# Graph kernel: mixes inside the counting, weighing and ordering products, and segment flags spread by matmuls with ones

## What was changed

`over_columns` is written out in full instead of looping over its middle part, and it can call something after each eight columns. One mix runs between the count of "D" and the weighing, two run inside the weighing and four inside each of the two ordering products; the distribution of the mixes over the tiles is adjusted so that their number stays the same. The flags no longer go through DRAM: each sorted id is compared with its neighbour (moved over by a product with a shifted identity), the result is transposed, laid out as a block diagonal, and spread to all partitions by products with ones, through four PSUM banks, from which VectorE copies it.

```diff
-MIX_D, MIX_S, MIX_PLACE = 5, 10, 12
-TILES_BY = {"D": 34, "S": 42, "ids": 48}
+MIX_EARLY, MIX_D, MIX_S, MIX_PLACE, MIX_ORDER = 4, 6, 10, 12, 4
+TILES_BY = {"D": 34, "S": 42, "ids": 48, "flags": 50, "runs": 54}
 WIDE = S_TILES * 128 + 4
 
 
-def over_columns(pe, product):
-
-
-    for t in range(8):
-        product(t, t == 0, False)
-    with pe.Fori(1, ET // 8 - 1) as i:
-        for m in range(8):
-            product(8 * i + m, False, False)
-    for t in range(ET - 8, ET):
-        last = product(t, False, t == ET - 1)
+def over_columns(product, between=None):
+
+    for t in range(ET):
+        last = product(t, t == 0, t == ET - 1)
+        if between and t % 8 == 7 and t < ET - 1:
+            between(t // 8)
     return last
...
-    seg_dram = {d: nc.dram_tensor(f"prep_ids_{d}", [tag[d].tiles * 128 + 1], F32).ap() for d in "DS"}
...
+        to_prev = sb("to_prev", [128, 128])
+        to_last = sb("to_last", [128, 128])
+        ones_bf = sb("ones_bf", [S_TILES, 128], BF16)
+        follows = {d: sb(f"follows_{d}", [128, tag[d].tiles]) for d in "DS"}
...
-        ids_f = {d: key_bc[d][:, :].bitcast(F32) for d in "DS"}
+        spread_out = {d: key_bc[d][0:tag[d].tiles, :].bitcast(BF16)[:, 0:tag[d].tiles * 128]
+                      .rearrange("p (t l) -> p t l", l=128) for d in "DS"}
...
+            beside = MIX_ORDER * sum(c + 1 >= TILES_BY[d] for d in "DS")
+            rest = 2 * CHUNKS - MIX_PLACE - ET // 2 - 2 * MIX_ORDER
+            return MIX_PLACE + ET // 2 + (c + 1 - ET // 2) * rest // (NODE_STEPS - ET // 2) + beside
+
+
+        RAW, COUNT_D, WEIGHED, COUNT_S, PREFIX, SHIFTED, ORDER_D, ORDER_S, NEIGHBOURS, TURNED = range(1, 11)
+
+        FLAG_PARTS = [(d, at, min(512, tag[d].tiles * 128 - at)) for d in "DS" for at in range(0, tag[d].tiles * 128, 512)]
+        FLAG_BANKS = [ps_look["D"], ps_look["S"], ps_sort, ps_tot]
...
-            for shift, by in ((to_next, -1.0), (to_first, 127.0), (up_16, -16.0), (down_112, 112.0)):
+            for shift, by in ((to_next, -1.0), (to_first, 127.0), (up_16, -16.0), (down_112, 112.0),
+                              (to_prev, 1.0), (to_last, -127.0)):
...
-            dve.wait_ge(pe_steps, TURNED)
-            link(nc.vector.tensor_copy(idsT["D"][0:D_TILES, :], ps_run[0:D_TILES, 0:128]))
-            mark["transposed"] = link(nc.vector.tensor_copy(idsT["S"][:, :], ps_run[0:S_TILES, 128:256]))
+            dve.wait_ge(pe_steps, NEIGHBOURS)
+            for d, at in (("D", 128), ("S", 256)):
+                count = tag[d].tiles
+                mark["follows"] = link(nc.vector.tensor_tensor(follows[d][:, :], ps_look["D"][:, at:at + count],
+                                                               sorted_f[d][:, 0, 0:count], ALU.is_equal))
...
-            dve.wait_ge(flags_loaded, 32)
+            dve.wait_ge(pe_steps, TURNED)
+            for d, at in (("D", 0), ("S", 128)):
+                count = tag[d].tiles
+                mark["spread " + d] = link(nc.vector.tensor_tensor(
+                    spread_out[d], ps_run[0:count, at:at + 128].unsqueeze(1).broadcast_to([count, count, 128]),
+                    P.ident[0:count, 0:count].unsqueeze(2).broadcast_to([count, count, 128]), ALU.mult))
+            for n, (d, at, size) in enumerate(FLAG_PARTS):
+                dve.wait_ge(flags_spread, n + 1)
+                nc.vector.tensor_copy(tag[d].same_run[:, at:at + size], FLAG_BANKS[n % 4][:, 0:size]).then_inc(flags_kept, 1)
             for d in "DS":
                 m = tag[d].tiles * 128
-                ids = ids_f[d]
-                link(nc.vector.tensor_tensor(tag[d].same_run[:, 0:m], ids[:, 1:m + 1], ids[:, 0:m], ALU.is_equal))
                 link(nc.vector.memset(tag[d].same_run[:, m:m + 1], 0.0))
+            dve.wait_ge(flags_kept, len(FLAG_PARTS))
...
-            def store_ids():
-
-                pool.wait_ge(dve_steps, mark["transposed"])
-                for d in "DS":
-                    pool.dma_start(seg_dram[d][1:].rearrange("(h l) -> h l", l=128), idsT[d][0:tag[d].tiles, :])\
-                        .then_inc(stored, 16)
-                    pool.dma_start(seg_dram[d][0:1].rearrange("(a n) -> a n", a=1), minus7[:, :]).then_inc(stored, 16)
-
-            def spread_ids():
-
-                pool.wait_ge(stored, 4 * 16)
-                for d in "DS":
-                    m = tag[d].tiles * 128 + 1
-                    pool.dma_start(ids_f[d][:, 0:m], seg_dram[d].partition_broadcast(128)).then_inc(flags_loaded, 16)
...
-                if c == TILES_BY["ids"] + 4:
-                    store_ids()
-                if c == TILES_BY["ids"] + 6:
-                    spread_ids()
...
-                    for k in range(mixes_by(at[0] - 1), mixes_by(at[0])):
+                    beside = MIX_ORDER if at[0] + 1 in (TILES_BY["D"], TILES_BY["S"]) else 0
+                    for k in range(mixes_by(at[0] - 1), mixes_by(at[0]) - beside):
                         mix(k)
+                    if at[0] >= TILES_BY["runs"]:
+                        spread_flags()
                     at[0] += 1
+
+            flag = [0]
+
+            def spread_flags():
+
+                if flag[0] < len(FLAG_PARTS) and not flag[0]:
+                    pe.wait_ge(dve_steps, mark["spread S"])
+                for n in range(flag[0], min(flag[0] + 4, len(FLAG_PARTS))):
+                    d, at_, size = FLAG_PARTS[n]
+                    if n >= 4:
+                        pe.wait_ge(flags_kept, n - 3)
+                    first = at_ // 128
+                    nc.tensor.matmul(FLAG_BANKS[n % 4][:, 0:size], ones_bf[0:tag[d].tiles, :],
+                                     spread_out[d][:, first:first + size // 128, :].rearrange("p t l -> p (t l)"),
+                                     start=True, stop=True).then_inc(flags_spread, 1)
+                flag[0] = min(flag[0] + 4, len(FLAG_PARTS))
...
-                over_columns(pe, lambda t, begin, end: nc.tensor.matmul(
+                over_columns(lambda t, begin, end: nc.tensor.matmul(
...
             count("D")
+            pe.wait_ge(factors_loaded, 2 * QUARTERS * RELATIONS * 16)
+            mix(0)
             pe.wait_ge(dve_steps, mark["weighted one-hots"])
...
-            over_columns(pe, weigh).then_inc(pe_steps, 1)
-            pe.wait_ge(factors_loaded, 2 * QUARTERS * RELATIONS * 16)
-            for k in range(MIX_D):
+            over_columns(weigh, lambda b: mix(1 + b // 2) if b % 2 else None).then_inc(pe_steps, 1)
+            for k in range(MIX_EARLY - 1, MIX_D):
                 mix(k)
             count("S")
...
-                over_columns(pe, order).then_inc(pe_steps, 1)
+                first = mixes_by(at[0] - 1) - MIX_ORDER
+                over_columns(order, lambda b: mix(first + b)).then_inc(pe_steps, 1)
             tiles_until(TILES_BY["ids"])
...
-            nc.tensor.transpose(ps_run[0:D_TILES, 0:128], sorted_f["D"][:, 0, 0:D_TILES], P.ident[:, :])
-            nc.tensor.transpose(ps_run[0:S_TILES, 128:256], sorted_f["S"][:, 0, :], P.ident[:, :]).then_inc(pe_steps, 1)
+            for d, into in (("D", 128), ("S", 256)):
+                count_ = tag[d].tiles
+                nc.tensor.matmul(ps_look["D"][:, into:into + count_], to_prev[:, :], sorted_f[d][:, 0, 0:count_], start=True, stop=False)
+                last = nc.tensor.matmul(ps_look["D"][:, into + 1:into + count_], to_last[:, :], sorted_f[d][:, 0, 0:count_ - 1],
+                                        start=False, stop=True)
+            last.then_inc(pe_steps, 1)
+            tiles_until(TILES_BY["flags"])
+            pe.wait_ge(dve_steps, mark["follows"])
+            nc.tensor.transpose(ps_run[0:D_TILES, 0:128], follows["D"][:, :], P.ident[:, :])
+            nc.tensor.transpose(ps_run[0:S_TILES, 128:256], follows["S"][:, :], P.ident[:, :]).then_inc(pe_steps, 1)
             tiles_until(NODE_STEPS)
```

More of the change, by code:

```diff
@@ L113, in prepare @@
         mask = sb("mask", [128, NODE_COLS])
-        idsT = {d: sb(f"idsT_{d}", [S_TILES, 128]) for d in "DS"}
-        minus7 = sb("minus7", [1, 1])
         minus_half = sb("minus_half", [128, NODE_COLS])
@@ L158, in prepare @@
         lookup_read = sem("lookup_read")
-        stored, flags_loaded = sem("prep_stored"), sem("flags_loaded")
+        flags_spread, flags_kept = sem("flags_spread"), sem("flags_kept")
         W1_loaded = sem("W1_loaded")
@@ L169, in mixes_by @@
                 return MIX_PLACE + c + 1
-            return MIX_PLACE + ET // 2 + (c + 1 - ET // 2) * (2 * CHUNKS - MIX_PLACE - ET // 2) // (NODE_STEPS - ET // 2)
-        RAW, COUNT_D, WEIGHED, COUNT_S, PREFIX, SHIFTED, ORDER_D, ORDER_S, TURNED = range(1, 10)
+            beside = MIX_ORDER * sum(c + 1 >= TILES_BY[d] for d in "DS")
[4 more added lines that the diff above has]
+        FLAG_BANKS = [ps_look["D"], ps_look["S"], ps_sort, ps_tot]
         def rows_of(array, c):
@@ L201, in _ @@
             link(nc.vector.memset(ones_wide[:, :], 1.0))
-            dve.wait_ge(pool_made, 7)
```

(7 more changed lines are left out.)

## The program it belongs to

```python
# first layer: in-degree with weights, and the projection h = x @ W1 of every node
h = x @ W
deg = jax.ops.segment_sum(w, dst, num_segments=n_nodes)
dinv = jnp.where(deg > 0, jax.lax.rsqrt(deg), 0.0)
...
# second layer: the weights of each relation are a mix of 30 bases of 512 x 512
w = jnp.einsum('rb,bio->rio', att, basis)
...
# all layers: sums over the edges that end in (or leave) a node
agg = jax.ops.segment_sum(msg, row, num_segments=x.shape[0])
```

## The kernel as it stood

| | before |
|---|---|
| time, median of 3 runs | 2741.88 us (2739.15 to 2746.36) |
| profiled execution, its own time | 2735.48 us |
| span of its profile | 2733.7 us |
| TensorE busy | 2281.6 us (83%) |
| VectorE busy | 1824.0 us (67%) |
| ScalarE busy | 1339.1 us (49%) |
| GpSimd busy | 1226.3 us (45%) |
| HBM read, written | 353.79 MB, 183.18 MB |

### Profiler output for the unedited kernel

One profiled execution on the slowest core, in us unless ns is written; L12 is line 12 of the kernel. 1 busy time (PEld: TensorE's weight loads), 2 busy tenths in 40 slices (PEclk: granted clock), 3 DMA queues, 4 the chain that ended last, 5 costly groups with the idle time before them and its releaser, 6 DMA issues. The chain is left out here.

```text
span 2733.7 us, 47184 instructions
## 1 busy us (share of the span) xinstructions
PE 2281.6 (83%) x11336; PEld 1773.1 (65%) x11336; DVE 1824.0 (67%) x4355; ACT 1339.1 (49%) x2521; POOL 1226.3 (45%) x1418
## 2 busy tenths in 40 slices
PE   5678977600799999898896999599999996999997
PEld 2355645300478888686785777478888885777886
DVE  7348120567577777686785777568788786667887
ACT  0123223500567777664554777544444453336776
POOL 3001111666655555386783778712322222325665
PEclk9799889555599999999898999799999998999999
DMA  7999698776666666588786899712222221547887
GB/s 215 229 243 269 174 281 230 218 213 209 183 185 200 204 198 198 176 156 146 139 155 191 297 301 302 259 39 82 87 78 82 87 77 52 160 143 249 276 268 227
DMA packets 274289, 511.22 MB, mean 187 GB/s; under 512 B 39653, under 2 KB 103081, under 8 KB 265880
## 3 DMA queue, kind: packets, MB, share of 16 engines
q1 hardware_dynamic: 215832, 377.24, 45.1%
q0 software_dynamic: 53712, 127.31, 19.5%
q10 hardware_dynamic: 4656, 5.64, 0.8%
HBM read 353.79 MB, written 183.18 MB: 196 GB/s over the span
## 5 line engine op out<-in xcount | busy, mean ns | idle before, releaser
L1297 PE MATMUL pM<-w_hi,xT_hi 128*128 128x512 f32 (+1 forms) x1606 | 669.9, 417 | 17.3 <-DVE xT_lo L1675 8.8
L1300 PE MATMUL pM<-w_hi,xT_lo 128*128 128x512 f32 (+1 forms) x1606 | 635.4, 396 | 0.0
L1299 PE MATMUL pM<-w_lo,xT_hi 128*128 128x512 f32 (+1 forms) x1606 | 633.1, 394 | 0.0
L1297 PEld LDWEIGHTS pM<-w_hi,xT_hi 128*128 128x128 f32 x1606 | 306.1, 191 | 86.6 <-issue 19.2
L1300 PEld LDWEIGHTS pM<-w_hi,xT_lo 128*128 128x128 f32 x1606 | 305.0, 190 | 68.4
L1299 PEld LDWEIGHTS pM<-w_lo,xT_hi 128*128 128x128 f32 x1606 | 307.1, 191 | 52.6
L1242 POOL TENSOR_TENSOR rstd<-ve,half 128x1 f32<-128x1 f32 x277 | 200.0, 722 | 293.2 <-DVE ve L1772 292.7
L1162 POOL DMA_INDIRECT rows<-rows_r,last_D x237 | 259.7, 1096 | 115.1 <-issue 43.8
L1285 PE MATMUL pT<-ident,y 128*128 128x128 f32 x496 | 107.7, 336 | 210.3 <-ACT y L1518 209.3
L1285 PEld LDWEIGHTS pT<-ident,y 128*128 128x128 f32 x496 | 66.6, 165 | 251.3 <-issue 200.1
L1285 PE MATMUL pT<-ident,rows 128*128 128x128 f32 x1112 | 163.7, 277 | 66.7 <-DMA rows<-rows_x,receivers 26.3
(11 more groups left out here) (326 smaller groups left out, 4899.7 us busy)
## 6 DMA issues: line engine op xcount, KB each, us to landing
bases<-in_L_gnn_basis_dram SPq DMA_DIRECT2D x64, 960.0 KB, 10.3
rows_x<-rows SPq DMA_DIRECT2D x237, 256.0 KB, 3.2
rows<-rows_x SPq DMA_DIRECT2D x237, 256.0 KB, 4.3
low_bc<-in_x_dram SPq DMA_DIRECT2D x79, 256.0 KB, 10.3
rows<-in_x_dram SPq DMA_DIRECT2D x79, 256.0 KB, 2.8
rows_a<-rows SPq DMA_DIRECT2D x79, 256.0 KB, 2.7
rows<-rows_a SPq DMA_DIRECT2D x79, 256.0 KB, 4.1
out_dram<-rows SPq DMA_DIRECT2D x79, 256.0 KB, 4.1
```

The source lines that it names most:

```text
L1297: nc.tensor.matmul(dst[:, 0:width], hi[:, at], high_w(k), start=begin and k == 0, stop=False, skip_group_check=not begin)
L1299: nc.tensor.matmul(dst[:, 0:width], hi[:, at], low_w(k), start=False, stop=False, skip_group_check=not begin)
L1300: last = nc.tensor.matmul(dst[:, 0:width], lo[:, at], high_w(k), start=False, stop=k == k_tiles - 1, skip_group_check=not begin)
```

## Timing with the edit

The changed kernel took 2716.55 us (median of 4 runs, 2712.77 to 2730.85) beside 2744.12 us for the kernel before (4 runs, 2739.15 to 2750.69): a ratio of 0.99, 95% interval 0.9859 to 0.9941, or about 27 us less (27.6 us between the medians). The profiled execution of the changed kernel was its slowest, 2730.85 us (span 2729.1 us); that of the kernel before, 2735.48 us, was faster than all its timed ones. The two spans therefore differ by 4.6 us only, and the stretches have to be compared, not the ends.

A forecast was written before the change was run, and what follows sets the result against it. The prediction took transfers to bound the kernel up to about 480 us, with TensorE the next limit. Its terms, 27 + 20 - 5 = 42 us, led from 2741.9 to 2700 us, range 2680 to 2722 us.

The forecast's parts named there:

- Transfers bound the preparation before the change: Up to about 480 us transfers bound the kernel; late, DMA share 0.99 at 271 GB/s, TensorE next, about 14% away.
- The mixes inside the products give back two thirds of 42 us of idle transfer time, 27 us: Three mixes before the end of the weighing and four per ordering fill idle transfer time: about 27 of 42 us back.
- the holes: Idle transfer time in DMA slices 3 and 4 (15 us), 22 and 23 (17 us), 25 and 26 (about 10 us).
- The early mixes fill the first hole only in part, since mix 2 has to wait for a load that begins after mix 0.: DMA slices 3 and 4, 15 us idle: only partly regained, as mix 2 waits for a load beginning after mix 0.
- The spreads of the ids give 20 us.: Dropping two id spreads, 5.4 MB at 271 GB/s, from the full stretch of 350 to 400 us saves 20 us.
- TensorE's limit costs 5 us.: 21 added matmuls of up to 512 columns and tighter tiles press on TensorE: 5 us off the gain.
- Behind the preparation nothing changes: After the preparation, the later stages stay unchanged and move forward as a block.
- The way to the slower side: mixes that wait inside the orderings, and flags that land at the end of the preparation, 2752 us.: Mixes wait for bases in an ordering, it ends late, the next stage waits for flags: 2752 us; slower 0.03.

## Looking back

### Why the prediction came out as it did

The main cause of the measured gain is one that the sum had no term for: the counting, weighing and ordering products were written out instead of looped. With that alone the kernel took 2707.7 us beside 2740.6 us, a ratio of 0.9873 (0.9838 to 0.9908), and the whole change reached 0.9900 (0.9859 to 0.9941), 27 us. The predicted 2700 us lay 17 us below the measured 2716.6 us, inside its range of 2680 to 2722 us, and that is partly luck: a gain that the sum did not have stands in for one that did not come.

**Transfers bound the preparation before the change.** This held where it was tested, in the late stretch (from the end of the ordering of S to the last tile). With half of each tile's product with W1 left out, it stayed at 147.7 us against 148.7 us.

**The mixes inside the products give back two thirds of 42 us of idle transfer time, 27 us.** This step failed, and for the mixes in the orderings even in its sign. It took the holes for a fixed thing that needed mixes to fill them. They were made by slow products: in the looped weighing and ordering of D of the kernel before the DMA share was 0.25 and 0.27, because the two slots of bases are refilled only after a mix, the slots of x only after a tile's transposes, and neither runs while TensorE is in a product. Around the ordering of D, 23.7 us lay between one load of bases and the next. Written out, this ordering took 5.6 us in place of 16.1 us, the two loads of bases came 12.4 us apart, and the DMA share was 0.96 with no mix inside. So a shorter product paid although transfers are the limit: with the products written out and nothing else changed the two orderings fell by 18.6 us and the begin of the second block moved by 19.4 us more than that of the ordering of D. Of the 15.3 us by which the counts and the weighing fell, only 4.7 us were left where the ordering of D begins. In all the five products fell by 33.9 us, the begin of the second block moved by 24.1 us and the median time by 33 us; the 9 us beyond the begin are not explained, and lie within the spread of the executions behind it.

Within the change the four mixes per ordering then had little to fill. Taking them out of the changed kernel gave 2701.9 us in place of 2716.6 us, and the second block began at 436.8 in place of 463.4 us; putting them into a kernel with no early mixes took it from 2698.4 to 2709.9 us, and the begin of its second block from 439.3 to 452.7 us. They cost 11 to 15 us of the time. In the changed kernel TensorE waits 5.6 us for bases inside the ordering of D and 8.4 us inside that of S. It also waits 8.2 us before the ordering of D: with fewer mixes among the tiles it gets there at 257.2 us, and VectorE has the operands at 265.4 us (262.8 and 262.1 us with the mixes left among the tiles). The tiles behind the orderings get only 5.5 us shorter.

**The early mixes fill the first hole only in part, since mix 2 has to wait for a load that begins after mix 0.** Right in outcome, and the wait was there, but small: mix 2 waited 1.02 us for its bases. The larger one was not foreseen: the first mix waited 12.2 us for the coefficients, which land at 34 us, and the weighing behind it began 7 us later (36.0 in place of 28.7 us). Against the kernel without any mix inside a product, the early mixes alone moved the time from 2698.4 to 2701.9 us, within the spread of either kernel's executions, and the second block from 439.3 to 436.8 us, one profile each: nothing that can be told from zero.

**The spreads of the ids give 20 us.** Right in sign, too large. The new flags alone took 13.0 us off the time (2730.6 beside 2743.6 us) and 8.9 us off the begin of the second block; with the products written out they took 17.0 us off the begin, and 5.1 us with everything else of the change in place. A likely reason is that the transfers' time is saved in full only where transfers stay the limit, which in the late stretch of the changed kernel they do not.

**TensorE's limit costs 5 us.** The mechanism was right, the size too small. The late stretch of the changed kernel took 125.5 us at a DMA share of 0.90, and 112.1 us with half of the tiles' product left out, where the kernel before hardly moved: 13.4 us between TensorE's limit and the transfers'.

**Behind the preparation nothing changes.** Nothing on record contradicts it, but it can't be seen to the microsecond: from the begin of the second block to the end the profiled executions took 2253 us before, 2266 us after and 2250 to 2269 us over all kernels. The medians fell by 27 us where the begin moved by 17 us.

**The way to the slower side: mixes that wait inside the orderings, and flags that land at the end of the preparation, 2752 us.** Its first half did occur, at 11 to 15 us, and what hid it was the gain of the written-out products. Its second half did not: the flags were ready at 394 us, 69 us before the second block began. No sum stood behind the 2752 us.

In short: about -33 us for the written-out products, -6 to -13 us for the flags, nothing measurable for the early mixes, and +11 to +15 us for the mixes in the orderings, against -27 us measured. The parts are not quite additive, since each changes which engine limits the others.

The rival explanation by TensorE's clock, that the looped products were slow because they ran at the lower clock, falls on the ordering of D. Inside the loop of the kernel before a column took about 0.50 us at a granted clock of 1.00 (2.4 GHz) and at 0.50 (1.2 GHz) alike; written out it took 0.14 us at 1.00 and 0.25 us at 0.50. The weighing can't settle it by its recorded clock. That was 1.00 throughout, yet the written-out first and last columns of that product started their matmuls 0.067 us apart, as a later run did at 0.50 (0.037 us at 1.00), and the mix behind took 1.93 us in place of 1.06 us. But even at 0.067 us for each of its 120 matmuls the weighing would take 8 us (an estimate from these rows), and it took 15.1 us.

The clock adds to the cost of the mixes in the orderings: of the four mixes there that waited for bases, two took 1.93 and 1.94 us and two 1.06 us. The mean grant in the two orderings was 0.68 and 0.77 with mixes, and 1.00 in both written out without them; it was also 0.70 and 0.66 in the looped orderings, which had none. The Trainium skill, TensorE: Matmul & The Clock Gate, "Loop structure matters more than you think", warns of waits for DMA between matmuls as what lets the engine go cold; by that, mixes belong where their bases have long landed. The grants with and without mixes agree with it, and those of the looped orderings show that such waits were not the only way to the lower clock.

The Trainium skill, Runtime: NRT & Kernel Launch, "Instruction fetch mechanics", says that a taken branch whose target is not in the fetch window stalls the instruction fetch, and that kernels prefer full unrolling where possible. The advice agrees with this case, but the traces show a price of another kind beside it: a pause of 0.4 us at each turn of the loop, whose cause they do not name, and register operations of 32 to 79 ns between matmuls that can start 37 ns apart. That these operations set the pace inside a turn is argued from where they stand; the runs only compare the whole loop with straight code.

### What to carry to other kernels

Before work is moved to fill a hole in the transfers, ask what makes the hole long: where a slot is refilled only after a step that waits behind a product, a product that outlasts the loads already issued stops the transfers, and shortening it pays even when transfers are the limit. A runtime loop of short matmuls with register-computed offsets can take more than twice as long as the same matmuls in straight code; here five such products of 40 columns took 56.4 us with loops and 22.5 us written out. When a change bundles parts, time each: here two of four parts carried the gain and one gave a quarter to a third of it back.

### What the runs showed of the hardware that was not expected

Matmuls of 79 columns that start 0.037 us apart in straight code at a granted clock of 1.00, and 0.067 us apart at 0.50, started 0.11 to 0.24 us apart in the loop, with sequencer operations of 32 to 79 ns between them and a pause of 0.39 us at the turn. In a loop of the same kind the pace did not change when the granted clock halved (0.50 us for three matmuls at either).

The recorded grant is not always the pace of the engine: from 28.7 to 43.8 us of the kernel before it is 1.00, while matmuls in straight code started 0.067 us apart and the mix behind took the 1.93 us of the lower clock.

Executions of one kernel spread by up to about 20 us, and in two kernels the shorter ones had the higher mean granted clock: with flags and written-out products 2710.2, 2698.8, 2698.0 and 2689.6 us came with 0.902, 0.906, 0.906 and 0.909. Three runs of the changed kernel at 0.902 to 0.903 took 2713 to 2717 us, the one at 0.899 took 2730.9 us. In others the link is missing: two executions of the kernel before took 2741.2 us at 0.896 and 2746.1 us at 0.903. What sets the grant in an execution stays open.
